# Gathered neighbour rows: maxima of row halves in place of one strided reduction

## The chip, the core and the metric

The kernel runs on one core of one Trainium2 chip. The metric is the device time of one execution in microseconds (us). Engines are called as in the profile: PE (TensorE matmul), PEld (its weight load), DVE (VectorE), ACT (ScalarE), POOL (GpSimd), SP (SyncE).

## The reference, cut to what matters

Eight graphs of 2048 nodes with 256 features go through two layers, each with a residual. Layer 0 takes, for every node, the elementwise maximum over the normalised features of its first 25 neighbours:

```python
vals, idx = jax.lax.top_k(scores, S)             # S = 25 lowest neighbour numbers
feats = jax.vmap(lambda x, i: x[i])(X, idx)      # (B, N, 25, 256)
feats = jnp.where(valid[..., None], feats, neg_inf)
agg = feats.max(axis=2)
agg = jnp.where((degree <= S)[..., None], jnp.maximum(agg, 0.0), agg)
out = jax.nn.relu(jnp.einsum('bnf,fo->bno', jnp.concatenate([X, agg], -1), W) + b)
```

Layer 1 is a graph attention with four heads over the same adjacency. The change touches only the `max` over the gathered neighbours.

## The kernel before, in words

Nodes are handled in 128 tiles of 128 nodes (16 tiles for each of the 8 graphs). Within a graph the nodes are ranked by their number of neighbours, so a ranked tile needs between 25 and 11 gathered rows per node (`SLOTS`, line 43), taken in the order `ORDER` (line 44): 25, 11, 23, 12, 21, 13, 20, 14, 19, 14, 18, 15, 18, 16, 17, 16. `group_size` (line 69) splits a tile's rows in three groups, g = 0, 1, 2, of 3 to 9 rows each. Over all 384 groups there are 8 of 3 rows, 72 of 4, 104 of 5, 104 of 6, 56 of 7, 32 of 8 and 8 of 9.

POOL gathers. For each tile `k` it issues one indirect DMA for the nodes' own rows (`gather_own`, line 558), one scatter of a finished tile (`scatter_row`, line 552), one indirect DMA for each gathered row of 128 x 256 values (`gather_group`, line 569), and for two tiles of each graph eight more for the lists of the next graph (`scatter_lists`, line 546). Each group has one buffer, so the gathers of group g of tile k wait until DVE is through with group g of tile k-1:

```python
free(pool, red_ok, 2 * ((k - 1) * NR + g + 1) if k else 0)
```

DVE takes the maxima in `take_max` (line 686), one half of the 256 features at a time, each half by one `tensor_reduce` (line 694) that reads down the rows of the group with a stride of a whole row. `whole_max` (line 697) then joins the three groups of a tile (lines 700 and 703).

Every engine runs a program written out by hand: an outer step `j`, and in it 16 slots `s`. DVE's slots hold, in this order, the masked edge products of the attention (`unit_edges`, line 816, one in every slot, read by PE as `gt`), pieces of the top-k search, of the attention's row work (lines 835 to 883), of the layer norm, and at the end of slots 4, 5, 9, 10, 14, 15 the two halves of the three groups (`MAXES`, line 891). Tile k is reduced in step k + 22 while the attention works on unit k - 19, so from tile 19 on both layers run side by side; after the last tile some 19 attention units remain. At the border between two graphs `values` (lines 798, 802, 805) rebuilds the attention's operand in some 16 slots in a row.

Of the kernel before, what the change touches and what calls it, by code (L numbers as in the profile page):

```python
# [19 lines left out]
ALU = mybir.AluOpType  # L20
ACT = mybir.ActivationFunctionType
AX_X = mybir.AxisListType.X
# [5 lines left out]
P = 128  # L28
# [13 lines left out]
NR = 3  # L42
# [26 lines left out]
def group_size(k, g):  # L69

    return (SLOTS[ORDER[k % NT]] + g) // NR


def gathered(k, g):

    return sum(group_size(i, g) for i in range(k + 1))


class Chain:
# [19 lines left out]
    def link(self, ins):  # L99
        self.done(ins)  # L100
        self.ready()


def free(eng, sem, n):

    if n > 0:
        eng.wait_ge(sem, n)
# [7 lines left out]
def graph_layers(nc, x, adj, w0, b0, w1, a_src, a_dst, bias1, gamma1, beta1, c_ident, c_bits, c_base, c_bit, c_ofs, c_own, c_levels, c_room, c_below, out):  # L115
    with ExitStack() as ctx:
# [3 lines left out]
        def sb(name, shape, dt=F32):  # L120
            return owner[-1].enter_context(nc.sbuf_tensor(name, shape, dt))
# [6 lines left out]
        def sem(name):  # L128
            sems.append(ctx.enter_context(nc.semaphore(name)))
            return sems[-1]  # L130
# [76 lines left out]
        gath = [sb(f"gath{g}", [P, GATH[g], C]) for g in range(NR)]  # L207
        part = sb("part", [P, NR, C])
# [78 lines left out]
        red_ok, agg_ok = sem("red_ok"), sem("agg_ok")  # L287
# [30 lines left out]
        def tile_at(k):  # L318

            return k if 0 <= k < NB else None  # L320
# [15 lines left out]
        def table_piece(j, s, offset):  # L336

            c, rest = divmod((j + 1) * NT + s - offset, NT // 2)
            return c if rest == 0 and 0 <= c < NX else None
# [39 lines left out]
        def whole_run(block):  # L379
# [214 lines left out]
            def _(dve):  # L594
                v = nc.vector
                link = Chain(dve, dve_c, fresh=True).link
# [89 lines left out]
                def take_max(k, g, half):  # L686

                    n = group_size(k, g)
                    if half == 0:
                        if g == NR - 1:  # L690
                            free(dve, hT_ps, k)
                        dve.wait_ge(g_in[g], gathered(k, g) * 16)
                    c = slice(half * P, (half + 1) * P)
                    v.tensor_reduce(part[:, g, c], gath[g][:, 0:n, c].rearrange("p s c -> p c s"), AX_X, ALU.max)\  # L694
                     .then_inc(red_ok, 1)

                def whole_max(k, piece):
                    dve.wait_ge(red_ok, 2 * (k * NR + 2 + piece))
# [232 lines left out]
                for j in STEPS:  # L931
                    i = j + 1
                    for s in range(NT):
                        for piece, offset in enumerate((5, 6, 7, 9, 10)):
                            c = table_piece(j, s, offset)
# [27 lines left out]
                        k = tile_at(j - LAG - 1)  # L963
                        if k is not None and s in MAXES:
                            take_max(k, *MAXES[s])
# [680 lines left out]
```

## Time and profile before

| what | value |
|---|---|
| median of 3 runs | 4323.76 us (4322.08 to 4329.93) |
| the profiled execution, its own time | 4333.21 us |
| its span | 4331.5 us |
| mean granted TensorE clock | 0.900 |
| DVE busy | 3568.3 us (82%) |
| PE busy | 3214.6 us (74%) |
| ACT busy | 2922.5 us (67%) |
| POOL busy | 2586.8 us (60%) |

Busy shares are means over stages with different limits, and issuing is not counted as busy. An engine's idle time ahead of an instruction is put down to what ended last before it started ("releaser"); "issue" there means that the engine waited for nothing that the profile shows. Where an instruction starts before the one ahead of it on its engine has ended, the two overlap in the rows.

### The profile page before, as it was taken

The page shows a single profiled execution, that of the slowest core. Times are in us where ns is not written, and L with a number is a line of the kernel's source. Part 1 is how long each engine was busy: PE and PEld are TensorE (multiplying, and loading weights), DVE is VectorE, ACT ScalarE, POOL GpSimd, SP SyncE. Part 2 cuts the span into 40 slices and gives each one's busy share as a digit, 9 for nine tenths or more (in the row PEclk, how much of TensorE's full clock was granted, in tenths as well). Part 3 has the DMA queues.
Part 4 walks back from the last instruction along what each step waited for, and adds up shares of the span by engine and source line. Part 5 has one row for each costly group of instructions (what it writes and reads, how often), then busy time and mean ns, then how long its engine had stood idle before and what let it go on. Part 6 is the DMA issues. An engine that isn't in the chain of part 4 may idle for free. (4 is left out here: it accounts for less than half of the span.)

```text
span 4331.5 us, 139338 instructions
## 1 busy us (share of the span) xinstructions
PE 3214.6 (74%) x55988; PEld 2942.7 (68%) x55988; DVE 3568.3 (82%) x9639; ACT 2922.5 (67%) x6970; POOL 2586.8 (60%) x2564
## 2 busy tenths in 40 slices
PE   1113433399878888798869987898879886998897
PEld 1112322398768877688758876888778776888897
DVE  4457765899898989898999989898989788886666
ACT  4544422478777877787778777787778666777675
POOL 0016777667766777577756775677757776772000
PEclk9998555699988999799979998999989997999899
DMA  6668865666665767575656666666756455553221
GB/s 204 223 209 257 262 188 184 189 194 211 201 188 180 222 188 218 165 225 178 218 170 209 204 203 180 184 216 194 220 169 198 135 156 150 150 163 97 67 79 29
DMA packets 365760, 788.21 MB, mean 182 GB/s; under 512 B 95137, under 2 KB 180786, under 8 KB 365106
## 3 DMA queue, kind: packets, MB, share of 16 engines
q1 hardware_dynamic: 236082, 424.25, 31.0%
q0 software_dynamic: 129024, 354.98, 27.2%
q8 instruction: 442, 7.24, 0.7%
q14 instruction: 212, 1.74, 0.1%
HBM read 625.23 MB, written 153.76 MB: 180 GB/s over the span
## 5 line engine op out<-in xcount | busy, mean ns | idle before, releaser
L569 POOL DMA_INDIRECT gath<-table,gidx x2176 | 2194.0, 1008 | 936.4 <-issue 637.0
L1248 ACT ACTIVATE rb<-srcb,kd 128x512 bf16<-128x512 f32 x2048 | 1422.9, 717 | 596.4 <-DVE gt L816 577.9
L1092 PE MATMUL acc<-val,gt 128*128 128x130 bf16 x24576 | 1672.4, 226 | 102.6 <-DVE gt L816 84.6
L1092 PEld LDWEIGHTS acc<-val,gt 128*128 128x128 bf16 x24576 | 1528.7, 100 | 176.5 <-DVE gt L816 107.3
L694 DVE TENSOR_REDUCE part<-gath 128x128 f32<-128x768 f32 (+6 forms) x768 | 1073.5, 1400 | 244.0 <-DMA gath<-table,gidx 243.4
L816 DVE TENSOR_TENSOR gt<-rb,maskq 128x512 bf16<-128x512 bf16 x2048 | 839.8, 418 | 195.6 <-PE acc L1092 172.7
L1108 PE MATMUL macc<-val,maskq 128*128 128x65 bf16 x24576 | 858.6, 195 | 60.6 <-issue 48.4
L1108 PEld LDWEIGHTS macc<-val,maskq 128*128 128x128 bf16 x24576 | 822.3, 99 | 67.3 <-issue 64.6
L1001 PE MATMUL tps<-identb,mask_h 128*128 128x128 bf16 x2048 | 193.6, 250 | 385.8 <-ACT mask_h L1164 385.5
L1001 PEld LDWEIGHTS tps<-identb,mask_h 128*128 128x128 bf16 x2048 | 146.9, 112 | 421.4 <-ACT mask_h L1164 401.0
L1174 ACT ACTIVATE mT<-tps,minus 128x1024 bf16<-128x1024 bf16 x256 | 282.0, 1102 | 88.6 <-PE tps L1001 88.6
L546 POOL DMA_INDIRECT idxs_d<-stage,ranku x128 | 133.6, 1044 | 310.1 <-DVE ranku L677 271.4
L1011 PE MATMUL kps<-w_sb,hT 128*128 128x256 f32 x1024 | 296.5, 440 | 8.0 <-ACT hT L1156 8.0
L1164 ACT ACTIVATE mask_h<-adj_h,minus 128x1024 bf16<-128x1024 int32 x256 | 290.9, 1136 | 0.0
L1234 ACT CAST val<-flat 128x520 bf16<-128x520 f32 x256 | 155.7, 618 | 135.9 <-DVE flat L802 118.6
L1011 PEld LDWEIGHTS kps<-w_sb,hT 128*128 128x128 f32 x1024 | 214.3, 220 | 41.7 <-ACT hT L1156 10.0
L1044 PE MATMUL cps<-r,hT 128*128 128x264 f32 x512 | 172.7, 466 | 90.4 <-ACT hT L1188 90.3
L617 DVE MAX8 k<-key 128x8 f32<-128x256 f32 x512 | 215.7, 421 | 3.4
L1044 PEld LDWEIGHTS cps<-r,hT 128*128 128x128 f32 x512 | 100.6, 219 | 125.6 <-ACT hT L1188 113.1
L735 DVE BATCH_NORM_STATS2 st<-outq 128x6 f32<-128x256 f32 x128 | 48.2, 418 | 155.3 <-DMA outq<-x 155.3
L1259 ACT ACTIVATE graw<-f,negm 128x64 f32<-128x64 f32 x512 | 170.3, 336 | 8.1 <-DVE negm L862 8.1
L552 POOL DMA_INDIRECT rows_d<-row,sidx x128 | 129.9, 1015 | 67.2 <-issue 38.4
(158 smaller groups left out, 3695.0 us busy)
## 6 DMA issues: line engine op xcount, KB each, us to landing
adj_h<-adj SPq DMA_DIRECT2D x256, 512.0 KB
maskT_d<-mT SPq DMA_DIRECT2D x128, 512.0 KB
maskq<-maskT_d SPq DMA_DIRECT2D x128, 512.0 KB
gath<-table,gidx POOLq DMA_INDIRECT x2176
table<-outq SPq DMA_DIRECT2D x64, 512.0 KB, 6.5
srcb<-src_d SPq DMA_DIRECT2D x128, 256.0 KB
hpl<-rows_d SPq DMA_DIRECT2D x128, 130.0 KB
hq<-rows_d SPq DMA_DIRECT2D x32, 520.0 KB
```

The lines of the kernel that those rows point to most:

```text
L569: pool.indirect_dma_start(out=gath[g][:, i, :], out_offset=None, in_=table_h[0:2 * (k // NT + 1) * ROWS], in_offset=at(gidx[k % 3][:, firs ...
L617: top.done(v.max(eight, key[:]))
L694: v.tensor_reduce(part[:, g, c], gath[g][:, 0:n, c].rearrange("p s c -> p c s"), AX_X, ALU.max)\
L816: v.tensor_tensor(gt[n % D][:].rearrange("p (t r) -> p t r", t=Q), rb[n % DR][:].rearrange("p (t r) -> p t r", t=Q), maskq[q % 2][:, :, jt ...
L1001: ins = turn(tps[:, i * P:(i + 1) * P], mask_h[hf][:, i * P:(i + 1) * P], identb[:])
L1011: mm(o, hT[:, i, :], w0_sb[:, i, :], start=(i == 0), stop=False)
L1044: ins = mm(cps[:, 0:W1N], h1T[:, i, :], r1[:, i, :], start=(i == 0), stop=(i == 1))
L1092: ins = mm(o, gt[n % D][:, t * P:(t + 1) * P], val[:, jt * H + h, part, :], start=(jt == 0 and part == 0 and t % 2 == 0), stop=(jt == NT - ...
L1108: ins = mm(macc[:, t * w:(t + 1) * w], maskq[q % 2][:, t, jt, :], val[:, jt * H + h, part, E + 1:V], start=(t == 0 and jt == 0 and part == ...
L1164: a.activation(mask_h[hf][:], adj_h[hf][:], ACT.Square, bias=minus1[:, 0:1], scale=4.0, accum_out=chk[k // NT % 2][:, 0, m % (2 * NT):m % ...
L1174: a.activation(mT[k % 2][:, hf * (NT // 2):(hf + 1) * (NT // 2), :].rearrange("p t r -> p (t r)"), tps[:], ACT.Sign, bias=minus1[:, 0:1], ...
L1248: a.activation(rb[n % DR][:], srcb[h % 2][:], ACT.Relu, bias=kd[b % 2][:, jt, h:h + 1], scale=BIG).then_inc(relu_ok, 1)
```

## The change

`take_max` no longer reduces. The first half call (slot 4, 9 or 14) takes the elementwise maximum of the first n // 2 rows of the group with its last n // 2 rows, in place. The second half call (slot 5, 10 or 15) waits for the first, halves what is left in the same way until two rows are left, and writes their maximum to `part`. `link` puts a wait on DVE's own completion behind each halving. All other lines stay.

```diff
-                    c = slice(half * P, (half + 1) * P)
-                    v.tensor_reduce(part[:, g, c], gath[g][:, 0:n, c].rearrange("p s c -> p c s"), AX_X, ALU.max)\
-                     .then_inc(red_ok, 1)
+                    got, left, done = gath[g], n - n // 2, 2 * (k * NR + g)
+                    if half == 0:
+                        v.tensor_tensor(got[:, 0:n // 2, :], got[:, 0:n // 2, :], got[:, left:n, :], ALU.max).then_inc(red_ok, 1)
+                    else:
+                        dve.wait_ge(red_ok, done + 1)
+                        while left > 2:
+                            pairs = left // 2
+                            link(v.tensor_tensor(got[:, 0:pairs, :], got[:, 0:pairs, :], got[:, left - pairs:left, :], ALU.max))
+                            left -= pairs
+                        v.tensor_tensor(part[:, g, :], got[:, 0, :], got[:, 1, :], ALU.max).then_inc(red_ok, 1)
```

## Rows read from the trace of the kernel before

**Rows 1.** The page's first part: busy time, share of the span and instructions of each engine.

```profile
PE 3214.6 (74%) x55988; PEld 2942.7 (68%) x55988; DVE 3568.3 (82%) x9639; ACT 2922.5 (67%) x6970; POOL 2586.8 (60%) x2564
```

**Rows 2.** Groups of POOL's instructions: busy us, mean ns of one, idle before and releasers.

```profile
L569 POOL DMA_INDIRECT gath<-table,gidx x2176 | 2194.0, 1008 | 936.4 <-issue 637.0 <-DVE part L694 284.4 <-DVE gidx L655 14.7
```

**Rows 3.** POOL busy from its first gather of neighbours to its last (share, clock, DMA).

```profile
332.50:3932.40 3599.90, 2567.14 (x2540) 0.89 0.63 193
```

**Rows 4.** Busy time by stretch after the last tile: PE, PEld, DVE, ACT, POOL, clock.

```profile
4100.00:4200.00 100.00, 100.00 (x2252) 99.90 (x2249) 66.81 (x193) 71.35 (x154) 0.00 (x0) 1.00 0.24 79
4200.00:4300.00 100.00, 99.03 (x2209) 98.59 (x2206) 66.17 (x192) 71.85 (x155) 0.00 (x0) 1.00 0.15 41
```

**Rows 5.** Who waited for whom, in 2184 to 2303 us and in 2303 to 2481 us.

```profile
POOL gath L569 <- DVE part L694: 34.5, 7, 14.7
...
DVE gt L816 <- PE acc L1092: 8.4, 7, 1.8
...
POOL gath L569 <- DVE part L694: 13.5, 5, 6.4
```

**Rows 6.** Groups of DVE's reductions by shape (elements, two halves to a group).

```profile
L694 DVE TENSOR_REDUCE part<-gath 128x128 f32<-128x768 f32 x208 | 307.8, 1482 | 90.1 <-DMA gath<-table,gidx 89.9
L694 DVE TENSOR_REDUCE part<-gath 128x128 f32<-128x640 f32 x208 | 261.5, 1260 | 78.5 <-DMA gath<-table,gidx 78.4
...
L694 DVE TENSOR_REDUCE part<-gath 128x128 f32<-128x896 f32 x112 | 190.7, 1703 | 18.1 <-DMA gath<-table,gidx 18.0
...
L694 DVE TENSOR_REDUCE part<-gath 128x128 f32<-128x512 f32 x144 | 149.0, 1036 | 3.2 <-DMA gath<-table,gidx 3.1
L694 DVE TENSOR_REDUCE part<-gath 128x128 f32<-128x1024 f32 x64 | 121.6, 1902 | 20.6 <-DMA gath<-table,gidx 20.5
...
L694 DVE TENSOR_REDUCE part<-gath 128x128 f32<-128x1152 f32 x16 | 33.5, 2101 | 33.5 <-DMA gath<-table,gidx 33.5
...
L694 DVE TENSOR_REDUCE part<-gath 128x128 f32<-128x384 f32 x16 | 9.4, 587 | 0.1
```

**Rows 7.** The same view: DVE's operations on two tensors that lie in SBUF.

```profile
L816 DVE TENSOR_TENSOR gt<-rb,maskq 128x512 bf16<-128x512 bf16 x2048 | 839.8, 418 | 195.6 <-PE acc L1092 172.7 <-ACT rb L1248 17.4 <-issue 0.7
...
L802 DVE TENSOR_TENSOR flat<-flat,val 128x520 f32<-128x520 f32 x128 | 88.5, 692 | 0.0
...
L703 DVE TENSOR_TENSOR part<-part 128x256 f32<-128x256 f32 x128 | 54.7, 428 | 4.4
```

**Rows 8.** Timeline (start us, us): POOL beside a reduction, then beside the edge product.

```profile
2014.92 1.49 DVE L694 TENSOR_REDUCE part<-gath 128x128 f32<-128x768 f32 x1
...
2015.15 0.95 POOL L569 DMA_INDIRECT gath<-table,gidx  x1 [0.32 <-issue]
2016.34 0.41 DVE L816 TENSOR_TENSOR gt<-rb,maskq 128x512 bf16<-128x512 bf16 x1
2016.40 1.16 POOL L569 DMA_INDIRECT gath<-table,gidx  x1 [0.30 <-issue]
```

**Rows 9.** Timeline: POOL beside two such operations without a wait between them.

```profile
2364.23 0.40 DVE L700 TENSOR_TENSOR part<-part 128x256 f32<-128x256 f32 x1
2364.42 1.40 POOL L569 DMA_INDIRECT gath<-table,gidx  x1 [0.31 <-issue]
2364.55 0.41 DVE L816 TENSOR_TENSOR gt<-rb,maskq 128x512 bf16<-128x512 bf16 x1
```

**Rows 10.** POOL's gathers in 340 to 610 us and in 2232 to 2250 us, as in rows 2.

```profile
L569 POOL DMA_INDIRECT gath<-table,gidx x194 | 184.7, 952 | 60.5 <-issue 57.3 <-DVE part L694 3.3
...
L569 POOL DMA_INDIRECT gath<-table,gidx x7 | 10.5, 1498 | 16.5 <-DVE part L694 14.7 <-issue 1.8
```

**Rows 11.** Instructions on the gathered tile: ns min/median/max, first and last start.

```profile
L569 POOL DMA_INDIRECT gath<-table,gidx x2176: 940/946/4089, 332.5 to 3931.4; - x198
```

**Rows 12.** Busy time by stretch inside one graph's tiles, columns as in rows 4.

```profile
2307.00:2471.00 164.00, 151.77 (x2906) 142.99 (x2904) 158.49 (x442) 133.59 (x333) 121.44 (x120) 0.98 0.66 205
2471.00:2630.00 159.00, 136.00 (x2352) 123.75 (x2349) 139.54 (x374) 119.00 (x295) 121.65 (x123) 0.96 0.66 208
```

## The prediction

> **What bounds the kernel now.** I read the busy shares first, then who waits for whom, then stretches. By the page DVE has the largest share, 82%, and POOL only 60% [rows 1]. That misleads, because the issue of a DMA is not counted. POOL's groups show 2176 gathers of 1008 ns, 637.0 us of issue between them, and 284.4 us in which POOL waited for the maxima of line 694 [rows 2]. From its first gather to its last POOL has 3599.9 us: 2567.1 busy with 2540 DMAs [rows 3], 284 waiting for line 694, and the rest, some 749 us or 0.295 each, issue. So **POOL's queue sets the pace of the two-layer part**: it is always generating a DMA, issuing one, or waiting for DVE. Before the first gather lie 332 us, behind the last some 399 us; there no tile is left, and from 4100 us PE is 99 to 100% busy [rows 4]. Neither end has a changed line on its path. The sum is 332 + 3600 + 399 = 4331, the span; the profiled execution took 4333.21, 9.5 us over the median of 4323.76, so I add the change to the median.
>
> Where POOL waits is to be seen at a border between graphs: 34.5 us in seven waits in 2184 to 2303, then 13.5 in five waits up to 2481 [rows 5]. Together that is 48 us for one of 16 tiles' rounds. Behind it, from 2471 to 2630, POOL's 121.65 us busy and 123 issues of 0.3 make 158.6 of 159 us [rows 12]: no wait is left to win there.
>
> **DVE's work.** By shape the reductions take 587, 1036, 1260, 1482, 1703, 1902 and 2101 ns a half for 3 to 9 rows [rows 6], 1073.5 us in all. The new operations have two f32 inputs; the rows have 428 ns for 256 elements and 692 for 520 [rows 7], so 0.42 + 0.27 for each further 256: 0.42, 0.69, 0.96 and 1.22 us for 1, 2, 3 and 4 pairs of rows. The last two lie outside the rows; taken by the pair at 0.42 each they could be 1.26 and 1.68, which would add 0.30 in 160 groups and 0.46 in 40, 66 us in all. I take the line, since two rows of that kind lie on it. A group costs, for n = 3 to 9: 0.84, 1.11, 1.53, 1.80, 2.07, 2.33 and 2.75, in place of 1.17, 2.07, 2.52, 2.96, 3.41, 3.80 and 4.20. Over the 384 groups (8, 72, 104, 104, 56, 32, 8) that is 645 us in 1080 instructions; the 312 links at 0.034 (line 703, which waits for DVE's own operation ahead of it, sat idle for 4.4 us in 128 [rows 7]) bring it to some 655. DVE is relieved of **419 us**, 3.3 a tile. The new wait on `red_ok` is one slot old when it is reached and holds nothing. `part` is written at the second half instead of both, its readers wait for the same count as before.
>
> The Trainium skill speaks against this gain. "VectorE: DVE Perf Modes", in its tier table, has `tensor_reduce` at one element per cycle like an f32 `tensor_tensor`; by its fixed 151 cycles at 0.96 GHz a half of six rows would take 957 ns, by estimate, and DVE would gain only some 58 us, so the time would come out some 100 us above the one below. The row has 1482 for this strided form, and the row decides.
>
> **What the 419 us are worth: POOL's waits.** Only the 284 can shrink. At this border 34.5 us go and 6.4, the longest wait behind it; the other 7.1 lie away from it [rows 5], in steps in which DVE has no slack, where it gains 3.3 a tile: I take all of these, over the graphs 35 us (five of 7.1). At the border DVE gains there, from the last group of the tile two ahead of it to the first of the fifth tile (25, 11, 23, 12, 21 rows and a third of 13), some 17 us. But in those steps DVE also waits for PE, 8.4 us [rows 5], and an earlier DVE only waits longer: I keep 10 to 11. Seven borders give 75. Last, a slower POOL (next part) waits less by itself, 2.5 us a border, 17. Sum **127**, say 130. The bounds are 0 and 284.
>
> **What it costs: POOL's DMAs.** This is where I chose. A gather that starts while a reduction runs takes 0.95; the one that starts at 2016.40, just behind an edge product of 2016.34 to 2016.75, takes 1.16 and ends some 0.8 after it [rows 8]. In the stretch in which DVE does little but reductions and searches gathers take 952, at the border, where DVE multiplies f32 tensors all the time, 1498 [rows 10]. So POOL reads something early in each DMA (its index column, it seems), and an operation of DVE with two SBUF tensors that is under way then holds it up to its end; a reduction never does. The change turns 1073 us of the harmless kind into 645 of the harmful one. In the whole stretch the excess over the median of 0.946 [rows 11] is 2567 - 2540 x 0.946 = 164 us [rows 3]. It comes with some 1600 us of such operations: 840 of the edge product, nine lines of 128 like line 703 (486), three like line 802 (266) [rows 7].
>
> Lower bound: the same price per us of operation, 164 / 1592 x 645 = 66. But a longer operation costs more than in proportion: it is met more often, and the wait is longer. With a DMA each 1.24 us an operation of length L costs L x L / 2.5; over the old ones this gives 145 + 81 + 73 = 299, so the rows show 0.55 of it. The new ones give 177 by it, times 0.55 is 97. Then there is joining: a gather met by line 700 waited, with 1.40, through the edge product behind it as well [rows 9]. A first half is followed by an edge product in the next slot, and is in place as line 700 is. Joined, an operation of length L and the 0.33 of the next cost 0.66 L / 2.5 more: 327 us of first halves and 256 second halves of 0.42, in 109 of 128 tiles, give 97. I count 60% of it, since this is one look and an operation that itself had to wait leaves a gap (an estimate). Together **155**; the upper bound is 97 + 97 and a rest for chance, 250.
>
> **Sum:** 155 - 130 = +25 us. Where the saved time goes: DVE, no longer late, waits for gathers; POOL, never waiting away from the borders, becomes late by its own longer DMAs. 4324 + 25 = **4349**.
>
> **Rivals.**
> *Faster: the waits go and the price is low.* With 66 for the DMAs and no loss to PE at the borders, the waits fall by 35 + 7 x 17.6 = 158: 66 - 158 = -92, 4232 us. For it: DVE is 97% busy in 2307 to 2471 [rows 12], where it, too, sets the pace. Against: in the same stretch POOL's 121.44 and 120 issues make 157 of 164 us, so at most 7 can be won there. Its own range is 4180 to 4305.
> *Even.* The terms differ by less than 8.6 us, 0.2%, which is about what a measurement of this kernel can tell from no change: 4315 to 4332.
> *Slower by more: the halving chain is never let go of.* If POOL, met by one link, waits for all the others as at the border, a quarter of the 2540 DMAs (runs of 0.9 ms in 3600 us) pay 1498 - 952: 349 us, against 160 of waits: +190, 4514. It decides if linked operations hand on their hold. Against: a wait on DVE's own operation leaves 0.034 us in which POOL may read [rows 7].
> *DVE is held as well.* If a new operation that starts during a DMA waits for its end, 1080 x 0.76 x 0.47 = 386 us take back DVE's gain; the waits stay and 100 come on top: 4424. Against: the edge product that started at 2364.55, inside a DMA, took 0.41 [rows 9]. The Trainium skill, "SBUF — State Buffer", in the section on its two separate sides, has such a lock held for the whole instruction by whichever of the two starts first; the trace agrees for POOL's side and not for DVE's.
> That the change does not do what it says is small beside these: the operations are of kinds whose rows are known.
>
> **Numbers.** Forecast (4333 to 4400) 0.42, faster 0.32, even 0.17, chain 0.07, DVE held 0.02. Faster by over 0.2%: 0.32. Within: 0.17. Slower: 0.51. The range must reach into the faster case, since it holds a third: from 4215, which leaves out a third of that case, to 4405, which leaves out the two dear rivals and a little of the forecast.
>
> **What would show it.** DVE's busy time should fall by some 420 us, with 1080 operations of line 694's successors at 0.42 to 1.22 us. POOL's gathers should rise from 1008 ns to about 1070, and to near 1000 in the stretch in which they had 952. POOL's waits for the maxima should fall from 284 to about 155, the borders keeping most of them, and DVE's waits for gathers should rise above 243. POOL's first to last gather should stay within 3600 and 3650. I am wrong if gathers stay under 1035 ns (then faster), or if the borders' waits vanish (DVE was alone on that path).

## The result and the profile after

| | median of the runs | profiled execution | its span |
|---|---|---|---|
| before | 4324.57 us (16 runs, 4319.08 to 4329.93) | 4333.21 us | 4331.5 us |
| after | 4311.75 us (16 runs, 4302.53 to 4318.36) | 4315.47 us | 4313.8 us |

The ratio of the medians is 0.9968, 95% interval 0.9960 to 0.9976: **13 us, 0.3%, faster**, where 25 us slower was forecast. It is a small difference of two large terms. The page's first part of the kernel after has DVE relieved of 411 us and POOL with 73 us more than in [rows 1]:

```profile
PE 3221.6 (75%) x55988; PEld 2952.8 (68%) x55988; DVE 3157.1 (73%) x9951; ACT 2915.8 (68%) x6970; POOL 2659.4 (62%) x2564
```

DVE's groups by shape in the kernel after (busy us, mean ns of one, idle before it). They stand in the place of the reductions of [rows 6]:

```profile
L823 DVE TENSOR_TENSOR gt<-rb,maskq 128x512 bf16<-128x512 bf16 x2048 | 848.1, 420 | 346.9 <-PE acc L1099 308.8 <-ACT rb L1255 28.9 <-issue 4.2
...
L702 DVE TENSOR_TENSOR part<-gath 128x256 f32<-128x256 f32 x384 | 162.7, 424 | 10.8
...
L695 DVE TENSOR_TENSOR gath<-gath 128x768 f32<-128x768 f32 x160 | 152.0, 950 | 225.6 <-DMA gath<-table,gidx 223.5 <-issue 2.0
L695 DVE TENSOR_TENSOR gath<-gath 128x512 f32<-128x512 f32 x176 | 119.3, 678 | 119.2 <-DMA gath<-table,gidx 119.0
...
L700 DVE TENSOR_TENSOR gath<-gath 128x256 f32<-128x256 f32 x216 | 90.5, 419 | 1.3
...
L700 DVE TENSOR_TENSOR gath<-gath 128x512 f32<-128x512 f32 x96 | 65.8, 685 | 0.4
...
L695 DVE TENSOR_TENSOR gath<-gath 128x1024 f32<-128x1024 f32 x40 | 48.7, 1218 | 93.0 <-DMA gath<-table,gidx 92.9
```

Line 695 is the first half, 700 a link, 702 the final maximum, 823 the edge product (816 before). The sizes 0.42, 0.69, 0.95 and 1.22 us are the line drawn through two rows of before, the two extrapolated ones included.

POOL's gathers in the kernel after, over the whole span, then in 340 to 610 us, the stretch with few other two-tensor operations:

```profile
L569 POOL DMA_INDIRECT gath<-table,gidx x2176 | 2257.0, 1037 | 845.9 <-issue 644.8 <-DVE part L702 184.0 <-DVE gidx L655 15.0
...
L569 POOL DMA_INDIRECT gath<-table,gidx x189 | 188.1, 995 | 57.6 <-issue 56.4 <-DVE gath L695 0.6 <-DVE part L702 0.6
```

So a gather went from 1008 to 1037 ns [rows 2], in the early stretch from 952 to 995 [rows 10], and POOL's waits for the maxima from 284.4 to 184.0. POOL busy from its first gather to its last (length, busy, clock, DMA), to hold against [rows 3]:

```profile
335.40:3917.60 3582.20, 2639.78 (x2540) 0.89 0.63 194
```

The row closes: 3582.2 against 3599.9 is -17.7, and the span fell by the same 17.7. (The medians differ by 13, since the profiled execution of before lies 8.6 us over its median and that of after 3.7.) Of the 17.7, DMAs are +72.6, the waits -98.3 (2.1 us of those left are put down to line 695), and the rest +7.9: 25 gathers that used to start out of a wait (2091 behind an issue before, 2116 after) now show their 0.30 us of issue, a small term that the prediction did not have.

Who waited for whom in the kernel after (us in total, times, longest). DVE's new time went into waiting, for gathers (243 before) and for PE (173 [rows 7]):

```profile
DVE gath L695 <- DMA gath<-table,gidx: 435.4, 110, 14.0
...
DVE gt L823 <- PE acc L1099: 308.8, 228, 4.4
...
POOL gath L569 <- DVE part L702: 184.0, 52, 13.7
```

The mechanism of the price can be seen one by one. Timeline of the kernel after (start us, us):

```profile
2480.25 0.96 DVE L695 TENSOR_TENSOR gath<-gath 128x768 f32<-128x768 f32 x1 [2.50 <-DMA gath<-table,gidx]
2480.43 1.60 POOL L569 DMA_INDIRECT gath<-table,gidx  x1 [0.30 <-issue]
2481.13 0.42 DVE L823 TENSOR_TENSOR gt<-rb,maskq 128x512 bf16<-128x512 bf16 x1
```

The DMA that starts 0.18 us into a first half takes 1.60 in place of 0.95 and ends 0.82 after the first half does (2481.21), as in [rows 8]. It does **not** wait for the edge product as well, which runs to 2481.55.

Where the two terms lie, added up per tile from POOL's rows on the timeline: waits for `part` or `gath`, and the gathers' time over 0.946 us each (the other DMAs have a further 29 us of excess before and 39 after):

| tiles | waits before, after | excess before, after |
|---|---|---|
| first graph | 3.3, 1.2 | 1.6, 13.0 |
| first six of each later graph | 207.1, 131.4 | 69.3, 88.1 |
| next six | 73.4, 52.9 | 43.1, 59.0 |
| last four | 0.6, 0.6 | 21.5, 38.5 |

The gain lies where POOL waits, behind the borders. In the first graph and in the last four tiles of each later one there is next to nothing to gain, and the price is paid in full.

### The profile page after: what moved, and what is told of

The parts are those of the page before. It is cut to its first block and busy times, and to the rows that moved or that the text cites. A ratio compares the mean times of both kernels' runs of the same rounds, so it can differ in the third digit from the quotient of the medians.

```text
span 4313.8 us, 139657 instructions
## 1 busy us (share of the span) xinstructions
PE 3221.6 (75%) x55988; PEld 2952.8 (68%) x55988; DVE 3157.1 (73%) x9951; ACT 2915.8 (68%) x6970; POOL 2659.4 (62%) x2564
## 5 line engine op out<-in xcount | busy, mean ns | idle before, releaser
L569 POOL DMA_INDIRECT gath<-table,gidx x2176 | 2257.0, 1037 | 845.9 <-issue 644.8
L695 DVE TENSOR_TENSOR gath<-gath 128x512 f32<-128x512 f32 (+3 forms) x384 | 323.4, 842 | 437.9 <-DMA gath<-table,gidx 435.4
L546 POOL DMA_INDIRECT idxs_d<-stage,ranku x128 | 132.8, 1037 | 311.3 <-DVE ranku L677 272.6
L1246 ACT COPY mraw<-macc 128x260 f32<-128x260 f32 x128 | 47.7, 373 | 183.5 <-PE macc L1115 181.7
L558 POOL DMA_INDIRECT hx<-table,sidx x128 | 131.6, 1028 | 65.1 <-issue 38.7
```

The costliest lines, as they stand in the source:

```text
L569: pool.indirect_dma_start(out=gath[g][:, i, :], out_offset=None, in_=table_h[0:2 * (k // NT + 1) * ROWS], in_offset=at(gidx[k % 3][:, firs ...
L695: v.tensor_tensor(got[:, 0:n // 2, :], got[:, 0:n // 2, :], got[:, left:n, :], ALU.max).then_inc(red_ok, 1)
```

## The experiments

Theory A: the change is a large gain (DVE's time, where POOL waits for it) less a price of nearly the same size (POOL's DMAs held by the new operations). The rival, B: both are small, because the waits that remain at the border come from PE and not from DVE's length. All times are medians of 4 to 11 runs, beside before on the same chip (4323.57 to 4325.48). Experiments 1 and 6 leave out rows of the maximum; they show what time is worth and cannot stand in for the kernel.

**1. Relief without the price.** Strided reductions as before, over fewer rows, so that DVE is as short as after and has no new two-tensor operation.

```diff
+n = {3: (2, 2), 4: (3, 3), 5: (3, 4), 6: (3, 5), 7: (4, 4), 8: (4, 5), 9: (5, 6)}[n][half]
 v.tensor_reduce(part[:, g, c], gath[g][:, 0:n, c]..., AX_X, ALU.max)
```

> Leaves out rows: the strided reductions of before, but over 2 to 6 rows a half, so many that a group costs DVE what it costs in the changed kernel (0.8 to 2.75 us), and no operation with two SBUF inputs is added. Theory A (two terms: the shorter maxima take away POOL's waits, and the two-input operations lengthen POOL's DMAs): POOL's gathers stay at about 1008 ns, its waits for line 694 fall from 284 to 170 to 190 us, and the time is 4205 to 4235 us. Theory B (one term: the longer DMAs cost nothing in the end, DVE's relief is worth no more than the changed kernel shows): about 4312.

4250.51 us, ratio 0.983 (0.9817 to 0.9842): -75, between the two and much nearer to A. DVE has 3173 us, gathers stay at 1007 ns, and the waits fall by 97. POOL's gathers, then DVE's reductions over 4, 3 and 2 rows:

```profile
L569 POOL DMA_INDIRECT gath<-table,gidx x2176 | 2191.8, 1007 | 841.6 <-issue 639.8 <-DVE part L695 187.1 <-DVE gidx L655 14.7
```

```profile
L695 DVE TENSOR_REDUCE part<-gath 128x128 f32<-128x512 f32 x248 | 257.8, 1040 | 76.4 <-DMA gath<-table,gidx 76.3
L695 DVE TENSOR_REDUCE part<-gath 128x128 f32<-128x384 f32 x352 | 204.7, 582 | 279.0 <-DMA gath<-table,gidx 278.6
...
L695 DVE TENSOR_REDUCE part<-gath 128x128 f32<-128x256 f32 x16 | 6.7, 419 | 0.1
```

The same relief without the new operations is worth 75 us, so they take back 4311.75 - 4250.51, some 61. The Trainium skill, "SBUF — State Buffer", section "Who interferes with whom", has a DVE instruction with two SBUF inputs contend with a GpSimd instruction that reads SBUF, and `tensor_reduce` never. The two kernels agree: with the same other work, gathers take 1007 ns where the maxima are reductions and 1037 where they are two-tensor operations.

**2. The price without the relief.** After, with a reduction whose result is overwritten added to each second half, so that DVE is as long as before.

```diff
 dve.wait_ge(red_ok, done + 1)
+m = {3: 2, 4: 4, 5: 4, 6: 5, 7: 5, 8: 6, 9: 6}[n]
+link(v.tensor_reduce(part[:, g, 0:P], got[:, 0:m, 0:P]..., AX_X, ALU.max))
```

> The changed kernel, with one strided reduction more in each second half (of 2 to 6 rows, its result overwritten), so that a group costs DVE about what it cost before. Theory A: the gathers stay at 1030 to 1040 ns, the waits come back to 230 to 280 us, and the time is 4355 to 4385. Theory B: 4320 to 4330, as before.

4397.39 us, 1.0171 (1.0156 to 1.0186): +72, above what was expected. With DVE at 3595 us:

```profile
L569 POOL DMA_INDIRECT gath<-table,gidx x2176 | 2268.9, 1043 | 914.0 <-issue 638.6 <-DVE part L704 258.8 <-DVE gidx L655 15.1
```

DVE is 27 us longer than before here, but POOL's waits are 24 us shorter, so that is not where the 72 us come from: the excess of all DMAs over 0.946 is 249 us, against 165 before. Minus 75 and plus 61 to 72: both terms are large and the change is their difference. B falls as an account of this change.

**3, 4. One part of the tiles.** The new form only in the first graph (`k < NT`, experiment 3), or only in the first six tiles of each later graph (`k >= NT and k % NT < 6`, experiment 4), and the strided reductions elsewhere:

```diff
+if k < NT:
     ...
+else:
+    v.tensor_reduce(part[:, g, c], gath[g][:, 0:n, c]..., AX_X, ALU.max).then_inc(red_ok, 1)
```

> Maxima of row halves in the first 16 tiles only, reductions in the other 112. There POOL never waits for DVE. Theory A: only the price is paid, some 14 us (4332 to 4342). Theory B: nothing, or DVE's 50 us of relief gives a little (4310 to 4326).

> Maxima of row halves only in the first six ranked tiles of graphs 2 to 8, where POOL waits for DVE; reductions in the others. Theory A: the borders' waits fall as in the changed kernel and the price is paid in 42 of 128 tiles alone: 4240 to 4275, faster than both kernels. Theory B: between both, 4315 to 4322.

Experiment 3: 4337.84 us, 1.0028 (1.0018 to 1.0038, 11 runs). Where POOL hardly waits the change costs 12 us, as expected; on the trace the excess of that graph's gathers goes from 1.6 to 13.2 us. Experiment 4: 4287.78 us, 0.9918 (0.9905 to 0.9931), better than both kernels, but short of what was expected. The gathers of experiment 4:

```profile
L569 POOL DMA_INDIRECT gath<-table,gidx x2176 | 2214.2, 1018 | 867.8 <-issue 638.4 <-DVE part L703 177.9 <-DVE part L706 36.8
```

Line 706 is the old form. In the next six tiles of each later graph POOL waits 76 us here (added up as in the table above), where after has 53. So the new form takes waits away in those tiles too; whether that is worth its price there is what experiment 7 asks.

**5. An opening behind the first half.** After, with a wait on DVE's own completion behind the first half, so that the edge product cannot follow without a gap.

```diff
 v.tensor_tensor(got[:, 0:n // 2, :], ..., got[:, left:n, :], ALU.max).then_inc(red_ok, 1)
+dve.wait_ge(red_ok, done + 1)
```

> The changed kernel with a wait on DVE's own first half right behind it, so that nothing can follow it without a gap. If a DMA of POOL that meets a first half were held through the edge product behind it too, as the forecast counted, the gathers would fall from 1037 ns to about 1012 and the time by about 55 us, to 4250 to 4262. If, as the profile after the change reads (4 of 154 such pairs), nothing is handed on, the gathers stay at 1032 to 1040 and the time within 6 us of the changed kernel's 4312.

4296.36 us, 0.9933 (0.9920 to 0.9946). That is 15 us better than after, with intervals apart, and neither what the one theory expected nor the other.

```profile
L569 POOL DMA_INDIRECT gath<-table,gidx x2176 | 2232.5, 1026 | 860.4 <-issue 641.6 <-DVE part L703 200.3 <-DVE gidx L655 14.8
```

The excess of all 2560 indirect DMAs falls from 237 to 209 us. On the timeline of after 4 of 154 gathers held by a first half with an edge product as the next operation waited for both (for about 20 of the 154 it came only after a gap); here none of 122 did. So joining can't be what the 15 us are. About as many gathers are held by a first half as before (236, 235 in after), but each for less.

**6. More relief.** Two rows in every half (`n = 2` in experiment 1's line), DVE at 2840 us.

> Leaves out rows: reductions over two rows in every half, 0.8 us a group, so DVE is relieved of some further 330 us beside the run with the changed kernel's DVE time; no operation with two SBUF inputs is added. If DVE's time in the maxima still sets the borders' waits, they go, and the time falls by a further 60 to 90 us, to 4160 to 4190. If PE and the rebuilding of the values set them by now, the waits stay at 140 to 180 us and the time at 4225 to 4250.

4200.24 us, 0.9706 (0.9693 to 0.9720): between the two expectations. POOL's gathers, then the reductions:

```profile
L569 POOL DMA_INDIRECT gath<-table,gidx x2176 | 2186.1, 1005 | 812.8 <-issue 638.8 <-DVE part L695 158.3 <-DVE gidx L655 15.7
```

```profile
L695 DVE TENSOR_REDUCE part<-gath 128x128 f32<-128x256 f32 x768 | 316.8, 415 | 483.5 <-DMA gath<-table,gidx 483.0
```

The waits fall by only 29 more for another 333 us of DVE, from 187 to 158, and 14 us more come from the DMAs' excess (171 to 157). Most of what is left, some 150 us of waits, did not go with shorter maxima. The three tiles behind a border, from the first gather of the fourth tile to that of the seventh, take 93 to 95 us for the second to sixth graph border here, 98 to 102 after, 108 to 113 before. In these stretches DVE is busy for 75 to 77 us here and waits 15 to 16 us for PE, which leaves next to nothing. So B has a share of the truth: what is left at a border is mostly DVE's other work and its chain with PE, not the maxima.

**7, 8. Finding the boundary.** The new form for `k >= NT and k % NT < 12`, and for all `k >= NT`.

> Maxima of row halves in the first 12 ranked tiles of graphs 2 to 8, reductions in the others. Theory A: the waits away from the border (some 30 us) go as well, the price of 42 more tiles is some 15 to 20: 4268 to 4284, a little faster than with six tiles (4288). Theory B (the price does not count): not faster than with six, 4288 to 4300.

> The changed kernel with reductions in the first 16 tiles. Theory A: the price of the first 16 tiles, measured alone as 12 us, comes off: 4296 to 4304. Theory B: no change, 4308 to 4316.

Experiment 7: 4284.16 us, 0.9908 (0.9893 to 0.9922), 4 us under experiment 4 with overlapping intervals, so it does not decide between its two theories: in the second six tiles 24 us fewer of waits are nearly paid back by 15 us more of excess. Experiment 8: 4301.25 us, 0.9942 (0.9930 to 0.9955). The parts add up: 8 leaves out the first graph's +12 and gives 4301 against 4312 after; from 8 to 7 the last four tiles of each graph drop out, and another 17 us go. Their gathers:

```profile
L569 POOL DMA_INDIRECT gath<-table,gidx x2176 | 2227.5, 1024 | 845.9 <-issue 640.7 <-DVE part L703 182.0 <-DVE gidx L655 14.7
```

```profile
L569 POOL DMA_INDIRECT gath<-table,gidx x2176 | 2250.5, 1034 | 844.9 <-issue 645.6 <-DVE part L703 180.5 <-DVE gidx L655 14.6
```

The waits are alike (182 and 181). What differs is the price: the excess of all DMAs is 203 us in experiment 7 and 227 in experiment 8.

**9. The same pairs in short operations.** Experiment 5 with the first half cut into operations of one pair of rows.

```diff
+for i in range(n // 2):
+    ins = v.tensor_tensor(got[:, i, :], got[:, i, :], got[:, left + i, :], ALU.max)
+    if i < n // 2 - 1:
+        link(ins)
```

> The kernel with the wait behind each first half (4296 us), its first half cut into one operation for each pair of rows, with a link between them: 1000 operations of 0.42 us in place of 384 of 0.42 to 1.22, some 115 us more for DVE. If a DMA waits only for the end of the operation that it meets, so that the price grows with the square of an operation's length, POOL's excess over 0.946 us a DMA falls by some 30 us (from 209 to 175 to 185), gathers to 1010 to 1016, and the time is 4280 to 4300, DVE's longer way taking part of it back. If the price goes with the sum of the operations' time, gathers stay at 1026 or rise, and the time is 4310 to 4330.

4288.48 us, 0.9915 (0.9897 to 0.9934). POOL's gathers, then DVE's pieces:

```profile
L569 POOL DMA_INDIRECT gath<-table,gidx x2176 | 2195.0, 1009 | 896.4 <-issue 637.8 <-DVE part L707 240.7 <-DVE gidx L655 14.6
```

```profile
L696 DVE TENSOR_TENSOR gath<-gath 128x256 f32<-128x256 f32 x1000 | 422.3, 422 | 361.5 <-DMA gath<-table,gidx 339.5 <-issue 0.4
```

DVE spends 422 us on the first halves in place of 323, and gathers are nonetheless back at 1009 ns. By each DMA's time over 0.946, put down to the operation that runs 0.125 us after its start, the first halves cost 85 us after, 68 in experiment 5 and 20 here. The excess of all DMAs falls from 209 to 164 us, more than the square of the length gave (175 to 185). The sizes of the first halves show the same inside one kernel: in after, one of 0.68 us costs POOL 93 ns on average, one of 0.95 costs 282 and one of 1.22 costs 580, and a piece of 0.42 costs 20 here. So the price goes by the length of a single operation, far more steeply than by the sum of the lengths. What DVE lost (some 100 us against experiment 5) returned as 40 us of POOL's waits.

**10, 11. Both lessons together.** The new form for `k >= NT and k % NT < 12` only, with the wait of experiment 5 (10) or the pieces of experiment 9 (11).

> Maxima of row halves in the first 12 ranked tiles of graphs 2 to 8 (4284 us), with the wait behind each first half. If the wait's 15 us come from POOL's excess in these tiles, two thirds of it are to be had here: 4268 to 4280. If it was chance in the meetings of DMAs and first halves, no change: 4280 to 4290.

> The same tiles, with the first halves cut into single pairs of rows and links. By the square of the length the excess falls by some 15 us and DVE takes some 60 us more: 4268 to 4284. If DVE's time decides there, slower than with whole first halves: 4285 to 4300.

Experiment 10: **4275.47 us, 0.9883** (0.9864 to 0.9901), the lowest median with all rows: 49 us below before, 36 below after. Experiment 11: 4278.03 us, 0.9886 (0.9867 to 0.9905), the same within the intervals; experiment 7 is not apart from either by its interval. They get there in different ways, 10 with fewer waits, 11 with shorter gathers:

```profile
L569 POOL DMA_INDIRECT gath<-table,gidx x2176 | 2215.0, 1018 | 862.3 <-issue 642.9 <-DVE part L704 197.7 <-DVE gidx L655 14.8
```

```profile
L569 POOL DMA_INDIRECT gath<-table,gidx x2176 | 2185.7, 1004 | 898.3 <-issue 637.1 <-DVE part L708 237.0 <-DVE gidx L655 15.0
```

## Why the prediction was wrong

**The step that failed: "What it costs: POOL's DMAs", 155 us.** It measured 73. Of the 155, 97 were for the new operations by their length; put down to operations as in experiment 9, first halves have 85 us and links and final maxima 14, together 99. The whole came out right partly by luck: the square gave the first halves 64 and the linked ones and final maxima 33, and the two errors cancel. The 58 for joining were wrong: the place of a first half looked like that of line 700 [rows 9], and one occurrence stood for all, but only 4 of 154 gathers waited for both. The trace of before already had the counterexample: behind line 703, the same operation as line 700 with the same edge product following without a wait, none of 21 held gathers waited for both.

The old operations, too, were taken as unchanged, while they cost 24 us less after (162 to 138); the largest part is the operation at line 855 (862 after), which met 47 DMAs before and 16 after and fell from 22 to 8 us. This goes with the new operations and not with DVE's relief: in experiment 1 (relief alone) that operation still meets 46 for 22 us, in experiment 2 (new operations alone) 19 for 7. So 99 + 0 - 24, less about 2 us that reductions had cost. The lower bound of 66, set aside as too low, was the nearest of the three figures, but by luck: it had neither the 99 nor the 24 in it.

**The second term, 130 us of waits, measured 98.** The border's 75 was right: 76 in the first six tiles of the later graphs. Away from it 23 us went and not 35, and the 17 that a slower POOL should save did not show on top: in experiment 1, where POOL is not slowed, the waits fell by 97, as much as in after. (Where DVE is not relieved, in experiment 2, a slower POOL does wait some 24 less.) Against the prediction's two terms, +25 became -26 by errors of 82 and 32 us; the 8 us of issue that showed again make it -18. The sign hung on the term with the weakest evidence.

**What held.** POOL's queue sets the pace: its stretch and the span fell by the same 17.7 us, though DVE lost 411 (419 forecast). The sizes of the new operations, early gathers near 1000 ns (995), the longer waits of DVE for gathers, and the borders keeping most of the waits came as described. "Wrong if gathers stay under 1035 ns (then faster)" named the right view; they came to 1037, so this sign said slower, and the kernel was faster. The sign was set too low: the 98 us of waits that went, less the 8 of issue, pay for some 36 ns on each of 2540 DMAs, so with gathers up to about 1044 ns (an estimate) the kernel would still have been faster. Of the rivals, "faster" was right in its direction and near in its price (66), not in its size: its waits were to fall by 158, and 4312 lies above its range of 4180 to 4305, between it and that of "even". The dear rivals fell: DVE is not held (the edge products that start inside one of POOL's DMAs take 0.42 on average, as the others do), and the chain lets go at each link (the linked operations and final maxima cost 14 us in all).

## What to carry to other kernels

Two operations that do the same work on DVE can differ in what they do to POOL: before faster instructions replace slower ones, price what the new kind does to the queue that sets the pace. Put such operations only where that queue waits anyway and leave the harmless kind elsewhere; here that turned -13 us into -39 (experiment 7). Where two large terms cancel, a factor read from a single occurrence decides the sign: count all its occurrences, in the old trace too.

## What was not expected of the hardware

- **Handing on a hold.** Before, a gather held by line 855 with the edge product behind it waited for both in 46 of 46 cases, by line 700 in 24 of 25; but by line 703 in none of 21; after, by a first half in 4 of 154, by line 862 still in 14 of 15. What decides is open: behind lines 700, 703 and 855, and behind most first halves, the edge product follows without a wait.
- **15 us from a wait.** A wait on DVE's own completion behind the first half helped (experiment 5) without any joining to break. On the trace the first halves' price falls from 85 to 68 us and the edge products' from 55 to 44. Experiment 10 against 7 shows 9 us in the same direction, with overlapping intervals, and their profiled executions do not differ (4282.78 and 4282.45). Why the wait helps is open: a reading of POOL's in the gap is not shown, and chance in how DMAs and operations meet is not excluded.
- **A jump in strided reductions.** For 128 outputs 2 rows take 419 ns, 3 take 582, and 4 take 1040 (experiment 1). The Trainium skill, "VectorE: DVE Perf Modes", in its tier table, has `tensor_reduce` at one element per cycle; with the 151 fixed cycles at 0.96 GHz that the Trainium skill has for an f32 `tensor_tensor` (same title, section on the TRN2 errata), that is an estimated 424, 557 and 691. The rows agree with it up to about 3 rows and part from it at 4.
